# Value products ahead of the score quad in each slot of an attention loop

### What is the reference?

```python
def _L0_xattn_ref(x, cond, mask, wq, bq, wk, bk, wv, bv, wo, bo):
    q = _w8a8_linear(x, wq, bq).reshape(B, N, H, D).transpose(0, 2, 1, 3)
    k = (cond @ wk.T + bk).reshape(B, L, H, D).transpose(0, 2, 1, 3)
    v = (cond @ wv.T + bv).reshape(B, L, H, D).transpose(0, 2, 1, 3)
    scores = jnp.einsum('bhnd,bhld->bhnl', q, k) * inv_sqrt_d + mask[:, None]
    attn = jax.nn.softmax(scores, axis=-1)
    o = jnp.einsum('bhnl,bhld->bhnd', attn, v)
    return _w8a8_linear(o.transpose(0, 2, 1, 3).reshape(B, N, C), wo, bo)

x = x + _L0_xattn_ref(_layernorm(x), ctx_2048, mask, ...)
x = x + _L0_attn_ref(_layernorm(x), ...)
x = x + _L0_ffn_ref(_layernorm(x), ...)
```

### What was edited?

At the end of each slot in TensorE's program, the call of `pv` moves from behind the call of `scores` to ahead of it. Nothing else is changed; waits go with their calls, and the other engines' programs are as they were.

```diff
@@ tile() of the TensorE program, the end of a slot
                             tokens(b - 1, 1 - u // PAIRS, bank_v[(u + 1) % 2])
+                        if not (first and u == 0):
+                            pv(n - 1, u - 1 if u else SLOTS - 1, 2 * i + (u - 1) // PAIRS, project)
                         hh, c = (h + 2, 0) if j == 3 else (h + 1, j + 1)
                         if not (last and hh > 3):
                             scores(i, hh, c)
-                        if not (first and u == 0):
-                            pv(n - 1, u - 1 if u else SLOTS - 1, 2 * i + (u - 1) // PAIRS, project)
```

### What does the profiler show before the change?

One profiled execution on the slowest core, in us unless ns is written; L12 is line 12 of the kernel. 1 busy time (PEld: TensorE's weight loads), 2 busy tenths in 40 slices (PEclk: granted clock), 3 DMA queues, 4 the chain that ended last, 5 costly groups with the idle time before them and its releaser, 6 DMA issues. The chain is left out here.

```text
span 1297.2 us, 31414 instructions
## 1 busy us (share of the span) xinstructions
PE 1125.7 (87%) x10996; PEld 926.2 (71%) x10996; DVE 712.3 (55%) x2012; ACT 622.5 (48%) x1225; POOL 425.5 (33%) x453
## 2 busy tenths in 40 slices
PE   1689999989989989989989999736996459999997
PEld 1668888878878878878878888633455347777776
DVE  6455555555555555645545555446586664444444
ACT  1337676666666756756656766621300212222221
POOL 4233143143142242242242341022453633333331
PEclk9779999999999999989999999976975679999999
DMA  5112032032031131130230320030000001111110
GB/s 162 32 52 65 14 77 66 14 79 64 16 79 50 29 79 37 42 79 14 66 79 2 78 53 2 1 127 20 1 2 1 1 25 49 36 49 36 49 36 32
DMA packets 34419, 58.22 MB, mean 45 GB/s; under 512 B 3895, under 2 KB 28599, under 8 KB 34280
## 3 DMA queue, kind: packets, MB, share of 16 engines
q1 hardware_dynamic: 34280, 56.34, 16.1%
HBM read 55.28 MB, written 1.05 MB: 43 GB/s over the span
## 5 line engine op out<-in xcount | busy, mean ns | idle before, releaser
L525 PE MATMUL turned<-ident_f,probs 128*128 128x128 f32 (+1 forms) x1664 | 237.8, 282 | 29.1 <-ACT probs_t L629 13.0
L687 DVE CUSTOM_DVE_ANT_0 probs<-scores,mask 128x384 f32<-128x384 f32 (+1 forms) x384 | 200.1, 571 | 104.2 <-PE attn_out L507 67.0
L525 PEld LDWEIGHTS turned<-ident_f,probs 128*128 128x128 f32 (+1 forms) x1664 | 187.3, 143 | 60.7 <-issue 40.2
L620 ACT ACTIVATE probs<-probs,neg_max 128x1601 f32<-128x1601 f32 x128 | 208.5, 1629 | 34.3 <-DVE neg_max L695 34.3
L465 POOL TENSOR_TENSOR out_masked<-out_copied,group 128x512 f32<-128x512 f32 x32 | 33.3, 1042 | 470.3 <-ACT out_copied L636 470.3
L629 ACT ACTIVATE probs_t<-turned 128x512 f32<-128x512 f32 (+1 forms) x384 | 171.5, 484 | 28.6 <-PE turned L525 28.6
L1253 PE MATMUL turned<-x_high,wgu_parts 128*128 128x512 f32 x400 | 125.7, 396 | 0.8 <-PEq L791 0.8
L148 POOL TENSOR_TENSOR ctx_parts<-ctx_raw,ctx_parts 128x768 fp32r<-128x768 f32 x64 | 114.8, 1793 | 5.1
L701 DVE COPY probs_t<-turned 128x512 f32<-128x512 f32 x128 | 88.4, 691 | 36.4 <-PE turned L525 35.6
L507 PE MATMUL scores<-keys_hi,queries 32*128 32x384 f32 (+1 forms) x768 | 87.4, 402 | 4.5 <-DVE neg_max_chunks L687 2.5
L174 PE MATMUL kv_proj<-ctx_parts,w_kv 128*128 128x384 f32 x384 | 88.4, 368 | 2.2 <-ACT qt_all L377 2.2
(11 more groups left out here) (346 smaller groups left out, 2194.3 us busy)
## 6 DMA issues: line engine op xcount, KB each, us to landing
ctx_raw<-in_ctx_t SPq DMA_DIRECT2D x48, 384.0 KB, 3.4
mask<-in_mask SPq DMA_DIRECT2D x32, 400.2 KB, 6.0
ctx_raw<-in_ctx_t SPq DMA_DIRECT2D x16, 450.0 KB, 3.7
wgu<-in_w_gu SPq DMA_DIRECT2D x25, 256.0 KB, 2.7
wdn<-in_w_dn SPq DMA_DIRECT2D x25, 128.0 KB, 2.5
o_all<-in_x SPq DMA_DIRECT2D x1, 1024.0 KB, 5.9
xb_ret_v<-in_x SPq DMA_DIRECT2D x1, 1024.0 KB, 5.8
wr<-in_w_qkvg SPq DMA_DIRECT2D x1, 1024.0 KB, 7.3
```

What stands on the lines that cost most here:

```text
L525: mm = pe.transpose(bank_t[g % 2][0:rows, q * P:(q + 1) * P], sm[(u // 4) % 2][u % 4][:, lt * P:lt * P + rows], ident_f[:, :])
L620: act.activation(sm[m][j][:, :], sm[m][j][:, :], ACT.Exp, bias=nmin[:, m, j:j + 1], scale=-1.0, accum_out=sums[s][:, 4 * m + j:4 * m + j + ...
L687: dve.tensor_tensor_reduce(out=sm[m][j][:, CO[c]:CO[c] + CH[c]], in0=bank_4[j][:, 0:CH[c]], in1=mk[s][:, CO[c]:CO[c] + CH[c]], scale=-1.0, ...
```

### How fast was the old version?

| what | value |
|---|---|
| median of 3 runs | 1298.39 us (1296.21 to 1299.67) |
| profiled execution, its own time | 1298.98 us |
| its span | 1297.2 us |
| PE busy | 1125.7 us (87%) |
| DVE busy | 712.3 us (55%) |
| ACT busy | 622.5 us (48%) |
| 400 to 600 us: PE, DVE, ACT busy | 189.02, 111.20, 129.81 us |
| 400 to 600 us: granted PE clock | 0.97 |

### What was expected?

TensorE was taken to bound the loop, busy 189 of 200 us. Thirty slots with j = 3 at 1.8 us add 54 us, other effects cancel with a few us of relief: 1350 us, range 1322 to 1368.

### What happened to the run time?

The kernel now needs 7.1% more time.

The kernel after takes 1388.18 us (median of 4 runs, 1385.86 to 1392.63) against 1297.3 us before (median of 4 runs, one more than in the table above): a ratio of 1.0705, with a 95% interval of 1.067 to 1.074. It is 91 us slower. The profiled execution is the slowest of the four, 1392.63 us, with a span of 1390.8 us.

The account below looks back on a forecast made before the run.

Parts of the forecast that it names:

- Ordinary slots cost nothing: Slots other than j = 3: keys_lo ends at 517.06, before TensorE reaches the slot's end at 517.38, so the swap is free.
- small gains: ScalarE starts each slot's work earlier relative to TensorE, removing small waits, above all at the loop's turn; a few us of relief.
- A late `neg_max` makes `keys_lo` late by 1.0 us in slots with j = 3: The preceding slot's quad comes 1.0 us later; neg_max, exponential, keys_hi and keys_lo follow, as ScalarE has no slack.
- In slots with j = 3 the quad no longer hides the wait, 0.82 us: At the end of j = 3 slots on TensorE, the score quad's 0.82 us stand behind the value products instead of covering their wait.
- the term of 30 x 1.8 = 54 us: In the 30 slots with j = 3 that project keys, the next slot starts 1.8 us later, 54 us in all.
- No matmul is added or removed, so only waits can change the time: TensorE, busy 189 of 200 us in the loop, keeps the same products, so the swap acts only through waits.
- the rest was taken to cancel: Waits of some tenths in slots without value projection against smaller waits for ScalarE: cancelling, with a few us of relief.

### Why was the prediction wrong: waits found, the clock left out?

The prediction gave 1350 us, in a range of 1322 to 1368, and 0.93 for slower. The kernel took 1388 us. The direction and the slots in which TensorE would wait were right; the size was not.

- **Ordinary slots cost nothing.** Right for slots that project values. With the swap in the slots with j = 0 and 1 alone they kept their times to 0.03 us. The slots without a value projection did grow: that at `u` = 8 by 0.5 us in each of seven tiles, and that at `u` = 0, behind the turn of the hardware loop, from 5.9 to 7.0 us. The prediction had set these off against small gains. That run was 13.7 us slower than the kernel before (ratio 1.0104), of which these slots explain about 7.
- **A late `neg_max` makes `keys_lo` late by 1.0 us in slots with j = 3.** Right. With the slots with j = 3 left in the old order and all others swapped, those with j = 3 grew by 1.0 us.
- **In slots with j = 3 the quad no longer hides the wait, 0.82 us.** Nearly right. With only those slots swapped they grew by 0.73 us. In the change as a whole such a slot takes 7.76 us instead of 6.05 where the clock stays up, so the term of 30 x 1.8 = 54 us measured 30 x 1.71 = 51 us.
- **No matmul is added or removed, so only waits can change the time.** This step failed. The prediction took every product at its length of before, so the sum had no term beyond the longer slots, and the rest was taken to cancel. But the time that TensorE was busy grew from 1125.7 to 1171.2 us for the same products, while its idle time grew by 48.1 us. The mean granted clock between 100 and 850 us fell from 0.99 to 0.93. The prediction had a price for waiting and none for what waiting does to the work behind it. The longer slots, 51 us, and the slower products, 45.5 us, come to somewhat more than the 91 us that were measured.

Here is how the clock falls in the kernel after (timeline of TensorE, then stretches with the granted clock in the third column from the end; the second number is TensorE's busy time):

```profile
381.80 1.06 PE L548 MATMUL chain<-probs_t,values 128*32 128x128 f32 x26 [1.74 <-DVE keys_lo L210]
383.88 1.97 PE L525 MATMUL turned<-ident_f,probs 128*128 128x128 f32 x8
```

```profile
379.00:382.00 3.00, 1.26 (x18) 1.02 (x20) 1.01 (x2) 3.00 (x6) 0.00 (x0) 1.00 0.00 0
...
383.00:386.00 3.00, 3.00 (x22) 2.56 (x19) 1.92 (x9) 2.38 (x4) 0.00 (x0) 0.51 0.00 0
386.00:389.00 3.00, 3.00 (x23) 2.96 (x21) 1.30 (x4) 0.90 (x2) 0.00 (x0) 0.93 0.00 0
```

A wait of 1.74 us stands ahead of the value products. These still run at full speed; then the clock is at 0.51, the lower of its two levels (1.2 of 2.4 GHz), and the eight transposes at the start of the next slot take 1.97 us instead of 1.09. TensorE is busy all the time there, so no idle time shows the loss; the granted clock and the longer products do. The Trainium skill, "TensorE: Matmul & The Clock Gate", Part 1, says that "the default state is throttled, and activity releases the throttle"; the trace agrees here, with 1.00 in the stretch that ends in the wait, 0.51 behind it, and 0.93 in the next one, in which TensorE was busy throughout.

That the low clock costs time by itself was shown by adding work. With wide, useless products in the wait of each slot with j = 3, the change took 1364.29 us, 69.1 above its own before, instead of 1388.18, 90.9 above; the slots with j = 3 still took 7.75 us, and the mean clock between 100 and 850 us was 0.98. Without the 60.2 us of added products TensorE was busy 1121.9 us there, as before the change. A fill with 11 or 16 transposes reached only 1375.28 us, 79.3 above its own before: TensorE's stop at the turn of the loop grew from 2.6 us on average to 6.3 us. With the few wide products it was 3.7 us.

The main cause of the measured outcome: on ScalarE the exponential that waits for `neg_max` stands ahead of `keys_hi`, so in 30 slots the value products, now first, wait for a `keys_lo` that the swap itself has delayed. With the change kept and only this exponential moved behind `keys_hi`, the kernel took 1303.43 us, a ratio of 1.0059 to before (1.0038 to 1.0079). So 83 of the 91 us hang on that chain, but for some 3 us that the moved exponential gains by itself, as it makes these slots 0.1 us shorter than before. About 51 us are longer slots. The rest is products at the low clock: 22 us of it are shown by the run with the useless products, and the size of the whole, up to 45.5 us, is read from the busy time.

Two things stay open. What brings the clock down isn't settled; the length of the wait alone doesn't decide it. Leaving out the slots at `u` = 15, behind which the loop turns, the kernel after had 23 waits of 1.7 to 2.3 us in slots with j = 3, and the clock fell behind 17 of them. With all slots swapped but those with j = 3, it fell behind 5 of 23 waits of 1.0 to 1.5 us, four of them of 1.2 us; with only those swapped it fell behind none of 23, though some lasted 1.47 us. This is also why the two halves of the change, 48.7 and 24.1 us, don't add up to 90.9 us: TensorE's busy time grew by 21.5 and 1.9 us in them, and by 45.5 us in the whole. And of the 13.7 us of the swap in the slots with j = 0 and 1, about half is not located, nor are the 7 us that stay with the exponential moved.

### What carries over to other kernels?

Before work is moved ahead of other work on the engine that sets the pace, look for what it waits for and whether the work behind it was covering that wait: here 0.7 to 0.8 us of cover and 1.0 us of lateness handed round through two other engines. When a change makes TensorE wait regularly, as here for 1.7 to 2.3 us in every fourth slot, price some of the products behind the wait at the lower clock too: here that was worth 45.5 us of busy time for the same count of products. A busy time that grows while the count of instructions stays is the sign to look for. And where an engine on the critical path waits for a copy, look on the copying engine for a long operation ahead of it that waits for something else: with that one moved, 83 of 91 us were gone.

### What did the hardware show that was not expected?

The granted clock fell to 0.5 behind some waits of 1.2 to 2.1 us in a loop in which TensorE was busy 89 to 92% of the time, and filling the waits with useless products made the kernel 22 us faster. The stop of TensorE at the turn of the loop, for which the profile of these kernels shows no releaser, went from 2.6 us on average to 6.3 us with 54 more products (and as many weight loads) in the loop's body, and to 3.7 us with 20 more. No run shows why.
